# Inverse norms of queries and keys: one power on GpSimd for a logarithm and an exponential on ScalarE

## The chip, the cores and the metric

The kernel runs on the eight cores of one Trainium2 chip at once. Each core has five engines with instruction streams of their own: TensorE (PE in the profile; its weight loads are PEld), VectorE (DVE), ScalarE (ACT), GpSimd (POOL) and SyncE (SP), which here only issues transfers. They meet at semaphores. The metric is the device time of the slowest core in microseconds; before the change it was 609.02, 609.41 and 612.62 us in three runs, median 609.41 us.

## The reference, cut to what matters

The input has 4 sequences of 512 tokens with 128 channels. A linear recurrence with a normalisation comes first, then six layers of windowed attention with a feed-forward part, then one attention over the whole sequence and a gated channel mix. The change concerns the six layers, whose attention is this (16 heads of 64):

```python
def l2norm(t):
    return t / jnp.maximum(jnp.linalg.norm(t, axis=-1, keepdims=True), 1e-12)

def attn_layer(x, Wqkv, qs, ksc, Wo):
    q, k, v = jnp.split(x @ Wqkv, 3, -1)          # 16 heads of 64 each
    q = l2norm(q) * qs
    k = l2norm(k) * ksc
    # rotary: q * cos * scale + rotate_half(q) * sin * scale, k with 1 / scale
    out = local_attention(q, k, v)                # windows of 32, each sees itself and the one before
    return out @ Wo
```

Each token therefore needs, in every layer, 16 inverse norms of queries and 16 of keys: one over the root of the sum of 64 squares, with the sum held above 1e-24.

## The kernel before, in words

Two cores share a sequence: each computes all 512 tokens of the six layers and its own half of the last stages. The tokens are cut into 4 tiles of 128, the layers into 24 **slots** (a slot is one tile of one layer). The loop over `p` on each engine is a hand-written software pipeline: in round `p`, slot `p` is projected, slot `p - 1` is rotated, scaled, turned and scored, slot `p - 2` goes through the weights of its attention, and slot `p - 3` through the feed-forward part. `at(stage, s, ...)` writes a stage down if the slot exists. The order of the lines in the five loops (L584, L828, L1179, L1295 and SP's L254) is the order in which each engine works, and nothing reorders it.

The columns of a slot's projection come in six chunks of 512: `c` 0 and 1 hold the queries of eight heads each, 2 and 3 the keys, 4 and 5 the values. For a query or key chunk:

- TensorE projects it (L322 to L324); ScalarE squares it out of PSUM (`square_chunk`, L672); VectorE multiplies it with the tables of cosine and sine (`rotate`, L944 and L948).
- VectorE sums the squares (`sum_squares`, L953), and for a pair of chunks holds the sums above the bound (`guard_norms`, L958, 128x16). `which` is 0 for the pair of queries, 1 for the pair of keys.
- ScalarE makes the inverse norms (`inverse_norms`, L679 and L681): the logarithm, and the exponential of -0.5 times it.
- GpSimd adds the sine part (`add_sine`, L1256) and multiplies by the inverse norms (`scale_heads`, L1262).
- TensorE transposes the result (`turn`, L330), ScalarE copies it out of PSUM (`keep_turned`, L704), TensorE scores (L347).

The feed-forward part of slot `p - 3` runs between these. Its normalisation is a chain across engines: VectorE centers (L1006) and squares (L1011), TensorE averages (`variance`, L398), ScalarE takes the inverse root (`deviation`, L638 and L640), VectorE scales and shifts (`scale_centered`, L1015, writes `f_norm`; `shift_centered`, L1021, writes `f_x`), TensorE multiplies (`gates` and `values_of`, L404), ScalarE loads another table and takes the GELU (L725).

In the round, GpSimd's list after `add_sine` of chunk 3 is: scale 2, scale 3, add 0, scale 0, add 1, scale 1, add 2. At the end of a layer six subtractions for the next layer's split weights (`split_weights`, L1239) stand between these. A wait holds all that stands behind it on its engine.

Of the kernel before, what the change touches and what calls it, by code (L numbers as in the profile page):

```python
# [26 lines left out]
ALU = mybir.AluOpType  # L27
# [46 lines left out]
def program(nc, a, out):  # L74
    with ExitStack() as ctx:
        def sb(name, shape, dt=F32):
            return ctx.enter_context(nc.sbuf_tensor(name, shape, dt))
# [24 lines left out]
        a_mix, a_cent, a_sq, a_rstd = (sb(n, [P, P]) for n in ("a_mix", "a_cent", "a_sq", "a_rstd"))  # L102
        gate, gated = sb("gate", [P, 3, P]), sb("gated", [P, 3, P])
        decay, carry, eps = sb("decay", [P, 1]), sb("carry", [P, 1]), sb("eps", [P, 3])
        gamma, rest = sb("gamma", [P, PAIRS]), sb("rest", [P, 2])
# [49 lines left out]
        def many(name, n):  # L155
            return [sem(f"{name}{k}") for k in range(n)]
# [3 lines left out]
        squared, rotated, added, scaled, turned, kept = (many(n, 4) for n in ("squared", "rotated", "added", "scaled", "turned", "kept"))  # L160
        norm2_done, guarded, logged, rnorm_done, p_turned, p_kept, weighed, o_scaled, o_turned, o_kept, out_mm = (many(n, 2) for n in ("norm2_", "guarded", "logged", "rnorm", "p_turned", "p_kept", "weighed", "o_scaled", "o_turned", "o_kept", "out_mm"))

# [45 lines left out]
        with nc.Block() as block:  # L208
            @block.sync
            def _(sp):  # L210
# [24 lines left out]
                layer_tail(1)  # L235
                sp.wait_ge(S["set_up"], 9)

# [41 lines left out]
            def _(pe):  # L279
# [10 lines left out]
                def mixer():  # L290
# [5 lines left out]
                    nc.tensor.matmul(g, w_mix[:, C:2 * C], state, start=True, stop=True).then_inc(S["m_mm"], 1)  # L296
                    pe.wait_ge(S["set_up"], 9)

# [325 lines left out]
            def _(act):  # L624
# [48 lines left out]

                def inverse_norms(s, which):
                    two = slice(2 * which, 2 * which + 2)
                    act.wait_ge(guarded[which], s + 1)
                    for c in (2 * which, 2 * which + 1):
                        after(act, scaled[c], s - 1)
                    nc.scalar.activation(rnorm[:, s % 2, two, :], norm2[:, s % 2, two, :], ACT.Ln).then_inc(logged[which], 1)  # L679
                    act.wait_ge(logged[which], s + 1)  # L680
                    nc.scalar.activation(rnorm[:, s % 2, two, :], rnorm[:, s % 2, two, :], ACT.Exp, scale=-0.5).then_inc(rnorm_done[which], 1)  # L681

                def deviation(s):
# [12 lines left out]
                def keep_turned(s, c):  # L696
                    t, four = s % TILES, slice(4 * (c % 2), 4 * (c % 2) + 4)
                    act.wait_ge(turned[c], s + 1)

                    after(act, S["scored"], s if c < 2 else s - 2)  # L700
                    if s == 0:
                        act.wait_ge(S["set_up"], 9)
                    dst = qT[:, four, :] if c < 2 else kT[:, four, W + P * t:W + P * t + P]
                    nc.scalar.activation(dst, turn_bank[c].rearrange("p (k n) -> p k n", n=P), ACT.Copy).then_inc(kept[c], 1)  # L704
# [118 lines left out]
                for c in range(6):  # L823
                    split_weights(0, c)
                act.wait_ge(S["set_up"], 9)
                for t in range(TILES):
                    mixer_deviation(t)
                for p in range(SLOTS + BEHIND):  # L828
# [7 lines left out]
                    at(keep_probs, p - 2, 0)  # L836
                    at(inverse_norms, p - 1, 0)
                    at(keep_probs, p - 2, 1)
# [13 lines left out]
                    at(table_for_roots, p - 3)  # L852
                    at(inverse_norms, p, 1)
                    at(keep_turned, p - 1, 1)
# [14 lines left out]
            def _(dve):  # L869
# [19 lines left out]
                def mixer():  # L889
# [23 lines left out]
                    def normalise(t):  # L913
                        dve.wait_ge(S["ln_rstd"], t + 1)
                        if t == 0:
                            dve.wait_ge(S["set_up"], 9)
                        for rows, dst in halves(t):
                            nc.vector.tensor_tensor(xa[rows, dst], drive[rows, tile_of(t)], mixed[rows, tile_of(t)], ALU.mult).then_inc(S["xa_ready"], 1)
# [299 lines left out]
            def _(pool):  # L1218
                def set_up():
# [5 lines left out]
                    nc.gpsimd.memset(kT[:, :, 0:W], 0.0).then_inc(S["set_up"], 1)  # L1225
                    nc.gpsimd.memset(ones[:, :], 1.0).then_inc(S["set_up"], 1)
                    for k, value in enumerate(EPS):
                        last = nc.gpsimd.memset(eps[:, k:k + 1], value)
# [25 lines left out]
                def add_sine(s, c):  # L1254
                    pool.wait_ge(rotated[c], s + 1)
                    nc.gpsimd.tensor_tensor(qk[:, s % 2, c, :], qk[:, s % 2, c, :], sine[:, c, :], ALU.add).then_inc(added[c], 1)  # L1256

                def scale_heads(s, c):
# [36 lines left out]
                for p in range(SLOTS + BEHIND):  # L1295
                    at(rotary_table, p)
                    at(add_sine, p - 1, 3)
                    at(scale_heads, p - 1, 2)
                    split_next(p - 1, 0)
                    at(scale_heads, p - 1, 3)  # L1300
                    split_next(p - 1, 3)
                    split_next(p - 1, 1)
                    at(add_sine, p - 1, 0)
                    at(scale_heads, p - 1, 0)
                    at(add_sine, p - 1, 1)
# [84 lines left out]
```

## Time and profile before

| what | value |
|---|---|
| runs | 609.02, 609.41, 612.62 us |
| span of the profiled execution, slowest core (2) | 608.7 us |
| spans of the eight cores | 601.5 to 608.7 us |
| median of the runs over that span | 0.7 us |
| busy on core 2: PE, DVE, ACT, POOL | 531.1, 479.2, 429.6, 327.0 us |
| granted TensorE clock, mean of core 2 | 0.984 |

The profiled execution is known by its span; what lies around the span is taken as the 0.7 us to the median of the runs. A core's busy time is the sum of its instructions' times. An instruction that is held after its start counts as busy while it is held. The rows of a timeline give the start and the length of an instruction (or of several of one kind in a row); in brackets stands the idle time of the engine before it and what ended that. A row of windows gives the stretch, its length, the busy time with the number of instructions of PE, PEld, DVE, ACT and POOL in this order, the granted clock, and the share and rate of the DMA engines.

### The profile page before, as it was taken

What the parts mean: (1) busy time and instruction counts of PE and PEld (TensorE: products, weight loads), DVE (VectorE), ACT (ScalarE), POOL (GpSimd) and SP (SyncE); (2) the same over time, 40 slices, a digit from 0 to 9 for tenths busy, and PEclk for the clock granted to TensorE, in tenths of its full rate; (3) what the DMA queues carried; (4) which work ended last, traced back from release to release, by engine and by line L of the source; (5) the groups of instructions that cost most, each with busy time, mean ns of one, the idle gap of its engine ahead of it and who ended that gap; (6) DMA issues with size and microseconds to landing.
All of it is one profiled execution on the core that took longest, in us unless ns stands there. A gap on an engine that the chain in (4) does not pass through costs nothing. (4 is left out here: it accounts for less than half of the span.)

```text
span 608.7 us, 18711 instructions; the slowest of 8 cores (601.5 to 608.7 us)
## 1 busy us (share of the span) xinstructions
PE 531.1 (87%) x7284; PEld 403.7 (66%) x7284; DVE 479.2 (79%) x903; ACT 429.6 (71%) x844; POOL 327.0 (54%) x302
## 2 busy tenths in 40 slices
PE   4488998997999989899998999899998887699995
PEld 1356777775777767787777777677777754455553
DVE  3588999998799999999999999999997642322236
ACT  2356887777777788777987778887776686576653
POOL 8487676456654667645775549754542200554420
PEclk9999999999899999999999999999999999799997
DMA  8722225214251142521334223332321000000000
GB/s 173 263 62 72 71 71 167 59 40 125 70 167 46 38 141 71 167 53 50 121 83 155 72 51 117 105 116 71 72 88 33 1 2 0 0 2 1 2 1 9
DMA packets 19958, 45.74 MB, mean 75 GB/s; under 512 B 4256, under 2 KB 5664, under 8 KB 18336
## 3 DMA queue, kind: packets, MB, share of 16 engines
q1 hardware_dynamic: 19872, 44.55, 26.4%
q8 instruction: 59, 0.97, 0.7%
q14 instruction: 27, 0.22, 0.1%
HBM read 20.03 MB, written 0.13 MB: 33 GB/s over the span
## 5 line engine op out<-in xcount | busy, mean ns | idle before, releaser
L1262 POOL TENSOR_TENSOR qk<-qk,rnorm 128x512 f32<-128x512 f32 x96 | 99.4, 1043 | 127.2 <-ACT rnorm L681 124.5
L1256 POOL TENSOR_TENSOR qk<-qk,sine 128x512 f32<-128x512 f32 x96 | 123.2, 1283 | 28.3 <-DVE sine L948 28.3
L322 PE MATMUL ps_gg<-w_split,xs_high 128*128 128x512 f32 x144 | 70.2, 487 | 5.6 <-issue 2.7
L627 ACT ACT_TABLE_LOAD x53 | 68.0, 1283 | 1.7 <-PEq L1384 0.7
L944 DVE TENSOR_TENSOR qk<-ps_gg,table 128x512 f32<-128x512 f32 x96 | 63.7, 664 | 6.0 <-ACT square L672 6.0
L672 ACT ACTIVATE square<-ps_gg 128x512 f32<-128x512 f32 x96 | 54.9, 589 | 17.9 <-PE ps_gg L324 17.8
L948 DVE TENSOR_TENSOR sine<-ps_gg,table 128x512 f32<-128x512 f32 x96 | 64.7, 674 | 0.0
L953 DVE TENSOR_REDUCE norm<-square 128x8 f32<-128x512 f32 x96 | 62.8, 675 | 0.7
L324 PE MATMUL ps_gg<-w_split,xs_low 128*128 128x512 f32 x144 | 58.7, 408 | 0.0
L323 PE MATMUL ps_gg<-w_split,xs_high 128*128 128x512 f32 x144 | 58.4, 406 | 0.0
L330 PE MATMUL ps_gg<-ident,qk 128*128 128x128 f32 x384 | 56.6, 280 | 0.6 <-ACT v L694 0.3
L404 PE MATMUL ps_f<-f_x,tail 128*128 128x128 f32 (+1 forms) x288 | 38.2, 282 | 21.6 <-DVE f_x L1021 21.6
L718 ACT ACTIVATE oT<-ps_gg 128x512 f32<-128x512 f32 x48 | 28.5, 596 | 38.1 <-PE ps_gg L377 38.0
L1239 POOL TENSOR_TENSOR w_split<-raw,w_split 128x512 fp32r<-128x512 f32 x36 | 46.1, 1289 | 12.2 <-ACT w_split L654 12.2
L369 PE MATMUL ps_o<-v_block,pT 128*32 128x128 f32 x1536 | 51.9, 276 | 0.0
L404 PEld LDWEIGHTS ps_f<-f_x,tail 128*128 128x128 f32 (+1 forms) x288 | 33.0, 179 | 26.8 <-DVE f_x L1021 26.8
L369 PEld LDWEIGHTS ps_o<-v_block,pT 128*32 128x32 f32 x1536 | 39.0, 109 | 16.6 <-issue 16.4
L347 PEld LDWEIGHTS ps_s<-kT,qT 64*32 64x32 f32 x3072 | 33.7, 105 | 21.7 <-issue 18.2
L330 PEld LDWEIGHTS ps_gg<-ident,qk 128*128 128x128 f32 x384 | 41.9, 141 | 8.2 <-issue 5.6
L347 PE MATMUL ps_s<-kT,qT 64*32 64x64 f32 x3072 | 42.3, 224 | 5.4 <-issue 4.9
L387 PE MATMUL ps_f<-oT,tail 128*128 128x128 f32 x384 | 46.9, 275 | 0.0
L1107 DVE RECIPROCAL kT<-ps_f 128x257 f32<-128x257 f32 x7 | 12.4, 1768 | 41.4 <-PE ps_f L508 41.4
(191 smaller groups left out, 1205.4 us busy)
## 6 DMA issues: line engine op xcount, KB each, us to landing
v_block<-v SPq DMA_DIRECT2D x144, 128.0 KB, 2.4
raw<-in_wqkv SPq DMA_DIRECT2D x6, 1536.0 KB, 7.7
tail<-in_tail SPq DMA_DIRECT2D x6, 1045.0 KB, 8.7
v_block<-v SPq DMA_DIRECT2D x84, 64.0 KB, 2.0
raw<-in_wqkv SPq DMA_DIRECT2D x3, 512.0 KB, 8.5
qks<-in_qks SPq DMA_DIRECT2D x6, 128.0 KB, 6.2
tail<-in_last SPq DMA_DIRECT2D x1, 704.0 KB, 5.2
rope<-in_rope SPq DMA_DIRECT2D x1, 512.0 KB, 8.6
```

Of the source, the lines that this page charges most:

```text
L322: nc.tensor.matmul(g, xs_high[:, s % 2, :], weights(s, 0)[:, part], start=True, stop=False)
L324: nc.tensor.matmul(g, xs_low[:, s % 2, :], weights(s, 0)[:, part], start=False, stop=True).then_inc(projected[c], 1)
L330: last = nc.tensor.transpose(g[:, k * P:(k + 1) * P], qk[:, s % 2, c, k * P:(k + 1) * P], ident[:, :])
L347: last = nc.tensor.matmul(ps_s[W * w:W * w + W, z * CHUNK + E * pair:z * CHUNK + E * pair + 2 * W], qT[rows, pair, W * w:W * w + W], kT[ro ...
L369: last = nc.tensor.matmul(heads(o[W * w:W * w + W, P * k:P * k + P]), pT[:, 4 * g + k, W * w:W * w + W], values[:, w, 4 * g + k, :, :], st ...
L404: last = nc.tensor.matmul(f[0:size, j * P:(j + 1) * P], w1[:, lo + j * P:lo + j * P + size], f_x[:, :], start=True, stop=True, skip_group_ ...
L627: nc.scalar.preload_act_table_set(name)
L944: nc.vector.tensor_tensor(heads(qk[:, s % 2, c, :]), heads(bank_of[c]), cos, ALU.mult)
L948: nc.vector.tensor_tensor(sine[:, c, :].rearrange("p (h s f) -> p h s f", s=2, f=E // 2), swapped, sin, ALU.mult).then_inc(rotated[c], 1)
L953: nc.vector.tensor_reduce(norm2[:, s % 2, c, :], heads(square[:, c, :]), AX_X, ALU.add).then_inc(norm2_done[c // 2], 1)
L1256: nc.gpsimd.tensor_tensor(qk[:, s % 2, c, :], qk[:, s % 2, c, :], sine[:, c, :], ALU.add).then_inc(added[c], 1)
L1262: nc.gpsimd.tensor_tensor(part, part, rnorm[:, s % 2, c, :].unsqueeze(2).to_broadcast([P, 8, E]), ALU.mult).then_inc(scaled[c], 1)
```

## The change

The two activations of `inverse_norms` and their two places in ScalarE's loop go. GpSimd gets `invert_norms`: a tensor_tensor power of the guarded sums (128x16) with a tile that holds -0.5 everywhere, at two places of its loop. The tile is filled once at the start, so that the waits for the set-up count to 10. VectorE's guard stays, and so do ScalarE's table loads.

```diff
+        minus_half = sb("minus_half", [P, 2, 8])
...
-                sp.wait_ge(S["set_up"], 9)
+                sp.wait_ge(S["set_up"], 10)
...
-                def inverse_norms(s, which):
-                    two = slice(2 * which, 2 * which + 2)
-                    act.wait_ge(guarded[which], s + 1)
-                    for c in (2 * which, 2 * which + 1):
-                        after(act, scaled[c], s - 1)
-                    nc.scalar.activation(rnorm[:, s % 2, two, :], norm2[:, s % 2, two, :], ACT.Ln).then_inc(logged[which], 1)
-                    act.wait_ge(logged[which], s + 1)
-                    nc.scalar.activation(rnorm[:, s % 2, two, :], rnorm[:, s % 2, two, :], ACT.Exp, scale=-0.5).then_inc(rnorm_done[which], 1)
...
                     at(keep_probs, p - 2, 0)
-                    at(inverse_norms, p - 1, 0)
                     at(keep_probs, p - 2, 1)
...
                     at(table_for_roots, p - 3)
-                    at(inverse_norms, p, 1)
                     at(keep_turned, p - 1, 1)
...
+                    nc.gpsimd.memset(minus_half[:, :, :], -0.5).then_inc(S["set_up"], 1)
...
+                def invert_norms(s, which):
+
+                    two = slice(2 * which, 2 * which + 2)
+                    pool.wait_ge(guarded[which], s + 1)
+                    nc.gpsimd.tensor_tensor(rnorm[:, s % 2, two, :], norm2[:, s % 2, two, :], minus_half[:, :, :], ALU.pow).then_inc(rnorm_done[which], 1)
...
                     at(add_sine, p - 1, 3)
+                    at(invert_norms, p - 1, 1)
                     at(scale_heads, p - 1, 2)
...
                     at(add_sine, p - 1, 0)
+                    at(invert_norms, p - 1, 0)
                     at(scale_heads, p - 1, 0)
```

GpSimd's list for one round in the middle of a layer, before (the names behind "waits" are semaphores: `rotated2` is VectorE's sine part of chunk 2, `added2` the addition, `rnorm1` the inverse norms of the keys, `rnorm0` those of the queries, `guarded1` and `guarded0` VectorE's guard of the sums):

```order
L1256 TENSOR_TENSOR qk<-qk,sine 128x512 [waits rotated3]
L1262 TENSOR_TENSOR qk<-qk,rnorm 128x512 [waits added2,rnorm1]
L1262 TENSOR_TENSOR qk<-qk,rnorm 128x512 [waits added3,rnorm1]
L1256 TENSOR_TENSOR qk<-qk,sine 128x512 [waits rotated0]
L1262 TENSOR_TENSOR qk<-qk,rnorm 128x512 [waits added0,rnorm0]
L1256 TENSOR_TENSOR qk<-qk,sine 128x512 [waits rotated1]
L1262 TENSOR_TENSOR qk<-qk,rnorm 128x512 [waits added1,rnorm0]
L1256 TENSOR_TENSOR qk<-qk,sine 128x512 [waits rotated2]
```

The same round in the changed kernel (L1247 is its `add_sine`, L1253 its `invert_norms`, L1259 its `scale_heads`):

```order
L1247 TENSOR_TENSOR qk<-qk,sine 128x512 [waits rotated3]
L1253 TENSOR_TENSOR rnorm<-norm2,minus_half 128x16 [waits guarded1]
L1259 TENSOR_TENSOR qk<-qk,rnorm 128x512 [waits added2,rnorm1]
L1259 TENSOR_TENSOR qk<-qk,rnorm 128x512 [waits added3,rnorm1]
L1247 TENSOR_TENSOR qk<-qk,sine 128x512 [waits rotated0]
L1253 TENSOR_TENSOR rnorm<-norm2,minus_half 128x16 [waits guarded0]
L1259 TENSOR_TENSOR qk<-qk,rnorm 128x512 [waits added0,rnorm0]
L1247 TENSOR_TENSOR qk<-qk,sine 128x512 [waits rotated1]
L1259 TENSOR_TENSOR qk<-qk,rnorm 128x512 [waits added1,rnorm0]
L1247 TENSOR_TENSOR qk<-qk,sine 128x512 [waits rotated2]
```

Each power stands right ahead of the first multiplication that reads it; the other instructions keep their order.

ScalarE's list around the inverse norms of the queries, before:

```order
L713 ACTIVATE pT<-ps_gg 128x512 [waits weighed0,p_turned0]
L679 ACTIVATE rnorm<-norm2 128x16 [waits scaled1,scaled0,guarded0]
L681 ACTIVATE rnorm<-rnorm 128x16 [waits logged0]
L713 ACTIVATE pT<-ps_gg 128x512 [waits weighed1,p_turned1]
L638 ACTIVATE rstd<-ps_f,eps 128x128 [waits normed,var_done]
L640 ACTIVATE rstd<-rstd 128x128 [waits var_logged]
```

And in the changed kernel (L705 is its `keep_probs`, L639 and L641 its `inverse_root`):

```order
L705 ACTIVATE pT<-ps_gg 128x512 [waits weighed0,p_turned0]
L705 ACTIVATE pT<-ps_gg 128x512 [waits weighed1,p_turned1]
L639 ACTIVATE rstd<-ps_f,eps 128x128 [waits normed,var_done]
L641 ACTIVATE rstd<-rstd 128x128 [waits var_logged]
```

The two activations are gone, and with them a wait for VectorE's guard that stood between the two copies.

## Rows read from the trace of the kernel before

**Rows 1.** The page, part 1: busy us (share of span) xinstructions of each engine.

```profile
PE 531.1 (87%) x7284; PEld 403.7 (66%) x7284; DVE 479.2 (79%) x903; ACT 429.6 (71%) x844; POOL 327.0 (54%) x302
```

**Rows 2.** Waits, whole run: engine, tile, line, what it awaited; total us, times, longest.

```profile
POOL qk L1262 <- ACT rnorm L681: 124.5, 36, 6.7
PE ps_f L404 <- DVE f_x L1021: 21.6, 22, 1.5
```

**Rows 3.** Windows of one slot: stretch, its us, busy us (instructions) per engine, clock.

```profile
258.10:276.40 18.30, 17.09 (x282) 13.91 (x282) 17.46 (x34) 13.78 (x28) 9.82 (x9) 1.00 0.24 59
258.10:266.50 8.40, 8.09 (x191) 6.00 (x192) 8.37 (x19) 6.04 (x12) 6.50 (x6) 1.00 0.01 2
266.50:273.20 6.70, 6.68 (x53) 6.43 (x54) 6.29 (x13) 5.22 (x11) 0.35 (x1) 1.00 0.41 100
```

**Rows 4.** Timeline of VectorE in the middle of a layer: start us, length us, instruction.

```profile
257.02 1.08 DVE L1021 TENSOR_SCALAR f_x<-f_norm,cols 128x128 f32<-128x128 f32 x1
...
272.11 0.17 DVE L958 TENSOR_SCALAR norm<-norm 128x16 f32<-128x16 f32 x1
272.23 0.29 DVE L1011 TENSOR_TENSOR cent<-cent 128x128 f32<-128x128 f32 x1
...
274.00 1.28 DVE L1015 SCALAR_TENSOR_TENSOR f_norm<-cent,cols,rstd 128x128 f32<-128x128 f32 x1 [0.36 <-ACT rstd L640]
275.32 1.08 DVE L1021 TENSOR_SCALAR f_x<-f_norm,cols 128x128 f32<-128x128 f32 x1
```

**Rows 5.** Timeline of GpSimd in the same slot.

```profile
272.85 1.04 POOL L1262 TENSOR_TENSOR qk<-qk,rnorm 128x512 f32<-128x512 f32 x1 [6.37 <-ACT rnorm L681]
273.85 1.28 POOL L1256 TENSOR_TENSOR qk<-qk,sine 128x512 f32<-128x512 f32 x1
275.28 1.04 POOL L1262 TENSOR_TENSOR qk<-qk,rnorm 128x512 f32<-128x512 f32 x1
...
281.49 2.04 POOL L1262 TENSOR_TENSOR qk<-qk,rnorm 128x512 f32<-128x512 f32 x2 [0.61 <-ACT rnorm L681]
```

**Rows 6.** Timeline of TensorE in the same slot.

```profile
272.84 0.39 PE L398 MATMUL ps_f<-cent,mean_w 128*128 128x128 f32 x2
...
274.87 0.66 PE L330 MATMUL ps_gg<-ident,qk 128*128 128x128 f32 x4
276.46 1.60 PE L404 MATMUL ps_f<-f_x,tail 128*128 128x128 f32 x12 [0.93 <-DVE f_x L1021]
```

**Rows 7.** Timeline of ScalarE in the same slot.

```profile
272.31 0.22 ACT L679 ACTIVATE rnorm<-norm 128x16 f32<-128x16 f32 x1
272.56 0.22 ACT L681 ACTIVATE rnorm<-rnorm 128x16 f32<-128x16 f32 x1
...
273.26 0.37 ACT L638 ACTIVATE rstd<-ps_f,eps 128x128 f32<-128x128 f32 x1
...
275.56 0.60 ACT L704 ACTIVATE qT<-ps_gg 128x512 f32<-128x512 f32 x1 [0.62 <-PE ps_gg L330]
```

**Rows 8.** VectorE's lines, count: least, median and most ns, first and last start.

```profile
L1015 DVE SCALAR_TENSOR_TENSOR f_norm<-cent,cols,rstd x24: 352/1276/1373, 66.5 to 485.0; 128x128 f32<-128x128 f32 x24
L1021 DVE TENSOR_SCALAR f_x<-f_norm,cols x24: 286/1084/1175, 67.8 to 485.3; 128x128 f32<-128x128 f32 x24
L1011 DVE TENSOR_TENSOR cent<-cent x24: 291/291/292, 64.7 to 483.3; 128x128 f32<-128x128 f32 x24
```

**Rows 9.** GpSimd's smaller two-input groups: xcount, busy us, mean ns, idle before.

```profile
L1252 POOL TENSOR_TENSOR table<-rope,qks 128x256 f32<-128x256 f32 x24 | 17.7, 736 | 1.1 <-DMA qks<-in_qks 1.1
L1233 POOL TENSOR_TENSOR x_in<-probs 128x128 f32<-128x128 f32 x4 | 1.9, 496 | 1.3 <-ACT probs L640 1.3
```

**Rows 10.** Timelines of GpSimd and VectorE at the end of a layer.

```profile
311.70 1.32 POOL L1239 TENSOR_TENSOR w_split<-raw,w_split 128x512 fp32r<-128x512 f32 x1
312.97 1.04 POOL L1262 TENSOR_TENSOR qk<-qk,rnorm 128x512 f32<-128x512 f32 x1
...
311.93 1.18 DVE L1021 TENSOR_SCALAR f_x<-f_norm,cols 128x128 f32<-128x128 f32 x1
```

More of the change, by code:

```diff
@@ L160, in program @@
         squared, rotated, added, scaled, turned, kept = (many(n, 4) for n in ("squared", "rotated", "added", "scaled", "turned", "kept"))
-        norm2_done, guarded, logged, rnorm_done, p_turned, p_kept, weighed, o_scaled, o_turned, o_kept, out_mm = (many(n, 2) for n in ("norm2_", "guarded", "logged", "rnorm", "p_turned", "p_kept", "weighed", "o_scaled", "o_turned", "o_kept", "out_mm"))
+        norm2_done, guarded, rnorm_done, p_turned, p_kept, weighed, o_scaled, o_turned, o_kept, out_mm = (many(n, 2) for n in ("norm2_", "guarded", "rnorm", "p_turned", "p_kept", "weighed", "o_scaled", "o_turned", "o_kept", "out_mm"))
         def heads(ap, e=E):
@@ L296, in mixer @@
                     nc.tensor.matmul(g, w_mix[:, C:2 * C], state, start=True, stop=True).then_inc(S["m_mm"], 1)
-                    pe.wait_ge(S["set_up"], 9)
+                    pe.wait_ge(S["set_up"], 10)
                     def m_mean(t):
@@ L701, in keep_turned @@
                     if s == 0:
-                        act.wait_ge(S["set_up"], 9)
+                        act.wait_ge(S["set_up"], 10)
                     dst = qT[:, four, :] if c < 2 else kT[:, four, W + P * t:W + P * t + P]
@@ L824, in _ @@
                     split_weights(0, c)
-                act.wait_ge(S["set_up"], 9)
+                act.wait_ge(S["set_up"], 10)
                 for t in range(TILES):
@@ L915, in normalise @@
                         if t == 0:
-                            dve.wait_ge(S["set_up"], 9)
+                            dve.wait_ge(S["set_up"], 10)
                         for rows, dst in halves(t):
```

## The prediction, on record before the changed kernel was run

> **What bounds the kernel now.** I read the totals first. TensorE is busy for 87% of the span, VectorE for 79%, GpSimd for 54% [rows 1]; a mean over the span does not say which engine sets the pace. The list of waits comes second. Its longest entry is the one that the change aims at: GpSimd stands 124.5 us before `scale_heads`, until the exponential of the inverse norms ends on ScalarE. That GpSimd waits costs nothing by itself, so third I take the windows of one slot in the middle of a layer [rows 3]. It lasts 18.30 us, the distance of two `f_x` [rows 4]. VectorE is busy for 17.46 us of it, TensorE for 17.09, ScalarE for 13.78, GpSimd for 9.82. From the end of one `f_x` to 266.50 VectorE works for 8.37 of 8.40 us; from there to 273.20 TensorE works for 6.68 of 6.70. The timelines tell what lies between 273.2 and the next `f_x`. TensorE's `variance` ends at 272.84 + 0.39 = 273.23 [rows 6], ScalarE's root starts at 273.26 [rows 7], VectorE's `f_norm` at 274.00 and `f_x` at 275.32, which ends at 276.40 [rows 4]; TensorE, idle for 0.93 us, starts `gates` at 276.46 [rows 6]. This ring of VectorE, TensorE, ScalarE and VectorE again makes the 18.30 us. TensorE waits so 22 times, 21.6 us in all [rows 2].
>
> In this ring `f_norm` and `f_x` take far more than their work. They take 352 and 286 ns where they are quickest, but 1276 and 1084 in the median [rows 8]. The reason stands in GpSimd's timeline [rows 5]: `f_norm` starts at 274.00, 0.15 after GpSimd started an addition (273.85 to 275.13), and ends at 275.28; `f_x` follows at 275.32, just behind a multiplication (275.28 to 276.32), and ends at 276.40. Each ends about 0.1 us after the GpSimd instruction that it met. What the change does to the time is, in the main, what it does to this meeting.
>
> The Trainium skill ("SBUF — State Buffer", section "Who interferes with whom") has a rule for it: a Vector instruction with two SBUF inputs, or in a two-port mode, and a GpSimd instruction that reads SBUF exclude each other, and the one that comes second is blocked until the first has ended. The trace agrees, with 1276 ns for 352.
>
> **The change part by part.**
>
> *ScalarE loses two activations of 0.22 us, twice per slot* [rows 7]. I cost this at nothing. Before the root at 273.26 ScalarE would be free some 0.4 us earlier, but `variance` ends only at 273.23, so the root and `f_norm` stay where they are. The other pair goes from a stretch in which VectorE is the busy one [rows 3]. Should a neighbour move, this is spare time that covers it.
>
> *GpSimd's power of the keys.* Today the keys' multiplications start at 281.49, after 0.61 us of idling [rows 5]; GpSimd is thus free at 280.88. A power of d us begins about there and moves these two and the next addition by d - 0.4 or so. Behind them come 6.37 us of idling [rows 5]. For d under 5 us this costs nothing.
>
> *GpSimd's power of the queries.* VectorE's guard ends at 272.11 + 0.17 = 272.28 [rows 4]. GpSimd's multiplication started 0.07 us after the exponential ended (272.56 + 0.22 = 272.78, then 272.85) [rows 5, 7]; I take 0.1 from a signal to a start on GpSimd, and 0.15 where GpSimd waits for its own result, as between 275.13 and 275.28. So the power runs from 272.4 to 272.4 + d, scale 0 from 272.55 + d to 273.6 + d, add 1 to 274.85 + d, scale 1 from 275.0 + d to 276.05 + d. With d = 0.3 that is today's timetable.
>
> *How long is the power?* No row shows one. Below it is bounded by a plain two-input operation: 496 ns for 128 elements, 736 for 256 [rows 9], 1.04 us for 512 [rows 5]; between the first and the last that is 1.4 ns per element on 0.31 us, so 0.34 us for 16. A power is a logarithm, a product and an exponential, each a row of simple steps. At 0.023 us for a plain pass over 16 elements, 20 passes give 0.8 us, 50 give 1.5, 100 give 2.6, which I keep as the upper end. I take 1.0 us, some 30 passes: nearer to the row of 0.34 than to the upper end, since only 16 elements are worked on.
>
 No run here shows it.
>
> *What DVE meets then.* With d between 0.5 and 1.4, `f_norm` comes at 274.00 while scale 0 is still running (to 273.6 + d), not behind the start of add 1. Does VectorE get in between two GpSimd instructions that stand back to back? At the end of a layer it did [rows 10]: GpSimd's subtraction ended at 313.02, its next instruction was already shown from 312.97, and `f_x` ended at 313.11, not behind that next one. So `f_norm` ends 0.15 after scale 0, at 273.75 + d, and `f_x` meets add 1 and ends 0.09 after it, at 274.95 + d. Today it is 276.40. The gain is 1.45 - d per slot: 0.45 us with d = 1.0. TensorE can follow, since its idle 0.93 us is exactly this wait, and the `turn` ahead of it ends near 275.5 [rows 6]. It needs scale 0, which ends at 274.6, before 274.87. VectorE's following work moves with `f_x`.
>
> *The sum.* 22 slots (the count of TensorE's waits) times 0.45 is 9.9 us. The other terms are nothing, or below 0.2 us (one memset of 16 columns beside the start's transfers). From the profiled span of 608.7, with 0.7 around it to the median of 609.4: **599.5 us**.
>
> **The rivals.**
>
> *Second case: the power itself holds up `f_norm`*, with d from 1.55 to 1.95. It ends after 274.0, `f_norm` slips in behind it, `f_x` behind scale 0 at 273.75 + d. But `turn` then waits for scale 0 (273.6 + d), so that `gates` starts at about 274.25 + d instead of 276.46: a gain of 2.2 - d, 0.25 to 0.65 us in 22 slots, 595 to 604 us. For it: a power in software may well take this long.
>
> *Third case: no change*, 606 to 612 us. Either d is below 0.5, so that `f_norm` still comes behind the start of add 1, today's timetable; or d falls between 1.2 and 1.55, where 1.45 - d is next to nothing; or between 1.95 and 2.4. That GpSimd's 124.5 us of waiting become shorter is then worth nothing, as the ring does not pass there.
>
> *Fourth case: slower, through a long power.* The place is `turn` of the first query chunk. From d = 2.2 its input comes so late that `gates` starts after 276.46, and each further 0.1 us costs 22 x 0.1. With d = 3 that is 17.6 us, 627; with d = 2.6, 618. For it: nothing in the trace bounds a power from above. Against it: only 16 elements.
>
> *Fifth case: slower, through the order at the port.* The squaring of the centered values (`cent2`, two SBUF inputs) starts at 272.23 [rows 4], about 0.1 before the power can. It has always taken 291 ns, because GpSimd was idle there [rows 8]. If the power got in first, `cent2`, `variance`, the root and `f_norm` would come d later; `f_norm` would again land in add 1, and `f_x` would end at 276.1 + d: a loss of d - 0.3, with d = 1.0 15 us, 625. Against it: VectorE starts the squaring ahead of the earliest start of the power in every slot of this kind. The skill's rule above, first come first served, speaks for this case only if the power comes first.
>
> **How the numbers follow.** Chances: forecast 0.30, second case 0.16, third 0.27, fourth 0.19, fifth 0.08. The likeliest gives 599.5, with d from 0.5 to 1.2 a range of 588.5 to 604 (at d = 0.5 TensorE's 0.93 us caps the gain, 22 x 0.93 = 20.5). The range over all cases goes from 589 to 624: left out are a little at the low end and the fourth case beyond d = 2.85. About 1%, 6 us, is what a measurement of this kernel can tell from no change. Faster by more: 0.46, the first two cases. Within: 0.27. Slower: 0.27.
>
> **What would show it.** The power's row on GpSimd, with d; `f_norm` and `f_x` together near 1.95 us instead of 2.4 (in the forecast `f_norm` about 0.75 and `f_x` about 1.2); the distance of two `f_x` near 17.85 instead of 18.30; TensorE's idle time ahead of `gates` near 0.5; the squaring still at 291 ns; ScalarE some 20 us less busy, with nothing on the path for it. Wrong would be the forecast if `f_x` ended in the old place although d lies between 0.5 and 1.2 (then VectorE does not get in between), if the squaring took longer, or if another wait took up the time that `f_x` gives back.

## The result and the profile after

The changed kernel takes 637.72 us in the median of four runs (636.18, 636.51, 638.93 and 669.45), the kernel before beside it 610.47: a ratio of 1.0435, 95% interval 1.0394 to 1.0475. Runs in which one die showed a lower granted clock than the other (669.45 here, at 0.81 to 0.84) are in no ratio, here and below. It is slower by 4.35%, where 599.5 us was forecast and 624 was the upper end of the range. The profiled execution has a span of 634.4 us on its slowest core (5), against 608.7 before.

The page after, its totals, the chain that ended last, and the groups that answer to [rows 1] and [rows 8] (busy us and mean ns of one, then idle time before them; in the last three, least, median and most ns and the first and last start):

```profile
PE 546.2 (86%) x7284; PEld 415.2 (65%) x7284; DVE 472.4 (74%) x903; ACT 415.1 (65%) x748; POOL 465.8 (73%) x351
...
POOL 34%; PE 17%; issue 10%; ACT 3%; DVE 2%; POOLq 0%; ACTq 0%; DVEq 0%
...
L1253 POOL TENSOR_TENSOR rnorm<-norm,minus_half 128x16 f32<-128x16 f32 x48 | 140.1, 2918 | 35.5 <-DVE norm L948 35.3
```

```profile
L1253 POOL TENSOR_TENSOR rnorm<-norm,minus_half x48: 2902/2914/2939, 29.7 to 479.1; 128x16 f32<-128x16 f32 x48
L1005 DVE SCALAR_TENSOR_TENSOR f_norm<-cent,cols,rstd x24: 350/352/355, 70.1 to 509.4; 128x128 f32<-128x128 f32 x24
L1011 DVE TENSOR_SCALAR f_x<-f_norm,cols x24: 286/286/289, 70.5 to 509.8; 128x128 f32<-128x128 f32 x24
L1001 DVE TENSOR_TENSOR cent<-cent x24: 277/291/293, 68.4 to 507.8; 128x128 f32<-128x128 f32 x24
```

Two things stand here. A power of 16 columns takes 2.91 us, three times the 1.0 that the sum took and beyond the 2.6 kept as upper end. And `f_norm` and `f_x` are at their quickest in all 24 slots, 0.35 and 0.29 us against medians of 1.28 and 1.08 [rows 8]. The change removed the delay that the prediction spoke of, more fully than forecast, and the kernel is still 4% slower.

GpSimd is now a third of the chain. The list of waits (engine, tile, line, what it awaited; total us, times, longest) shows who waits for it:

```profile
PE ps_gg L331 <- POOL qk L1259: 47.0, 26, 3.1
```

TensorE stands 47.0 us before `turn` until `scale_heads` on GpSimd ends; the 21.6 us before `gates` [rows 2] are gone from the list. The longest waits are 3 us, so the stretches have to be read apart.

**A slot in the middle of a layer** lasts 18.26 us from `f_x` to `f_x`, where it lasted 18.30 [rows 3 and 4]. Timelines of GpSimd, VectorE and TensorE in it (start us, length us, instruction, idle time before and its end), and a window of 18.30 us:

```profile
284.46 2.93 POOL L1253 TENSOR_TENSOR rnorm<-norm,minus_half 128x16 f32<-128x16 f32 x1 [2.40 <-DVE norm L948]
287.47 1.04 POOL L1259 TENSOR_TENSOR qk<-qk,rnorm 128x512 f32<-128x512 f32 x1
...
286.10 0.35 DVE L1005 SCALAR_TENSOR_TENSOR f_norm<-cent,cols,rstd 128x128 f32<-128x128 f32 x1 [0.35 <-ACT rstd L641]
286.49 0.29 DVE L1011 TENSOR_SCALAR f_x<-f_norm,cols 128x128 f32<-128x128 f32 x1
...
288.56 0.66 PE L331 MATMUL ps_gg<-ident,qk 128*128 128x128 f32 x4 [1.54 <-POOL qk L1259]
289.06 1.49 PE L405 MATMUL ps_f<-f_x,tail 128*128 128x128 f32 x12
```

```profile
284.50:302.80 18.30, 16.74 (x284) 13.82 (x283) 16.78 (x34) 13.12 (x24) 15.60 (x12) 1.00 0.25 63
```

`f_norm` starts at 286.10, in the middle of the power (284.46 to 287.39), and takes 0.35 us. `f_x` is ready at 286.78, but `turn` and then `gates` stand behind scale 0 until 288.56. TensorE's wait has grown from 0.93 [rows 6] to 1.54 us, while its busy time fell from 17.09 [rows 3] to 16.74. What it does from `gates` to the next `turn` takes 16.2 us instead of 16.7: VectorE, which has `f_x` behind it 1.8 us before `turn` starts, no longer makes it wait 0.28 us for a sine part, and one scoring takes 0.86 instead of 1.05 us. Behind `turn`, `gates` no longer waits for `f_x`. All this balances the longer wait, and the slot is as long as before.

**The end of a layer** is where the time went. VectorE's `f_x` at the two ends of such a pair of slots before, and at its ends and in its middle after:

```profile
293.62 1.08 DVE L1021 TENSOR_SCALAR f_x<-f_norm,cols 128x128 f32<-128x128 f32 x1
330.70 1.08 DVE L1021 TENSOR_SCALAR f_x<-f_norm,cols 128x128 f32<-128x128 f32 x1
```

```profile
304.75 0.29 DVE L1011 TENSOR_SCALAR f_x<-f_norm,cols 128x128 f32<-128x128 f32 x1
324.28 0.29 DVE L1011 TENSOR_SCALAR f_x<-f_norm,cols 128x128 f32<-128x128 f32 x1
346.72 0.29 DVE L1011 TENSOR_SCALAR f_x<-f_norm,cols 128x128 f32<-128x128 f32 x1
```

The pair took 37.08 us and now takes 41.97. In its middle, GpSimd's and TensorE's timelines and two windows:

```profile
319.77 2.58 POOL L1230 TENSOR_TENSOR w_split<-raw,w_split 128x512 fp32r<-128x512 f32 x2
322.31 1.41 POOL L1247 TENSOR_TENSOR qk<-qk,sine 128x512 f32<-128x512 f32 x1
323.68 2.90 POOL L1253 TENSOR_TENSOR rnorm<-norm,minus_half 128x16 f32<-128x16 f32 x1
326.66 1.04 POOL L1259 TENSOR_TENSOR qk<-qk,rnorm 128x512 f32<-128x512 f32 x1
...
327.76 1.12 PE L331 MATMUL ps_gg<-ident,qk 128*128 128x128 f32 x4 [2.93 <-POOL qk L1259]
328.67 2.77 PE L405 MATMUL ps_f<-f_x,tail 128*128 128x128 f32 x12
```

```profile
302.70:332.40 29.70, 24.44 (x341) 19.59 (x339) 26.13 (x48) 20.68 (x39) 29.31 (x21) 0.91 0.37 92
326.00:334.00 8.00, 6.24 (x60) 4.79 (x63) 5.63 (x12) 3.98 (x8) 6.37 (x7) 0.57 0.00 0
```

GpSimd works without a pause from 302.7 to 332.4 (29.31 of 29.70 us). The query power does not start when VectorE's guard is ready, at 322.38, but when the subtractions and the addition ahead of it are done, 1.3 us later. TensorE stands idle for 2.93 us, and behind that its granted clock is 0.57 in the mean of 8 us, near the lower of its two levels (1.2 of 2.4 GHz): the twelve matmuls of `gates` take 2.77 us instead of 1.49.

**The start** is the third place. Windows over the first rounds, before and after:

```profile
28.80:65.00 36.20, 31.36 (x456) 23.31 (x457) 31.75 (x57) 22.07 (x48) 25.96 (x24) 1.00 0.29 73
```

```profile
27.60:67.80 40.20, 33.01 (x449) 24.18 (x448) 33.48 (x50) 20.43 (x35) 39.30 (x29) 0.87 0.24 61
```

GpSimd worked for 25.96 of 36.20 us and now works for 39.30 of 40.20. These rounds have no feed-forward part and are short, so that two powers hardly fit; the granted clock is 0.87 instead of 1.00.

**The account**, from `f_x` to `f_x` on the slowest core of each kernel: the first comes at 70.5 instead of 67.8 us (+2.7; the rounds begin 2.8 us earlier on that core, and from GpSimd's first addition it is +5.5); the five pairs at layer ends take 209.6 instead of 190.1 us (+19.5; before, one of them took 41.1, the others 37.1 to 37.8); ten plain distances 18.26 instead of 18.34 each (-0.8); the last three distances 47.1 instead of 44.0 (+3.1, all of it in the one of 13.7, now 16.9, in which TensorE waits 2.12 us before `turn`); behind the last `f_x` +1.2. The sum is the 25.7 us between the spans.

### The profile page after: what moved, and what is told of

Same layout as the page of the kernel before. It is cut to its first block, busy times and chain, and to the rows that moved or that the text cites. A ratio compares the mean times of both kernels' runs of the same rounds, so it can differ in the third digit from the quotient of the medians.

```text
span 634.4 us, 18620 instructions; the slowest of 8 cores (627.9 to 634.4 us)
## 1 busy us (share of the span) xinstructions
PE 546.2 (86%) x7284; PEld 415.2 (65%) x7284; DVE 472.4 (74%) x903; ACT 415.1 (65%) x748; POOL 465.8 (73%) x351
## 4 chain that ended last, share of the span: by engine, by line
POOL 34%; PE 17%; issue 10%; ACT 3%; DVE 2%; POOLq 0%; ACTq 0%; DVEq 0%
POOL rnorm L1253 13%; POOL qk L1247 11%; POOL qk L1259 8%; PE ps_gg L489 3%; PE ps_s L489 2%; POOL w_split L1230 2%; PE ps_o L501 1%; PE ps_gg L501 1%; PE ps_gg L444 1%; POOL table L1243 1%; PE ps_f L458 1%; PE ps_f L530 1%; PE ps_f L405 1%; PE ps_f L388 1%; PE ps_f L425 1%
## 5 line engine op out<-in xcount | busy, mean ns | idle before, releaser
L1253 POOL TENSOR_TENSOR rnorm<-norm,minus_half 128x16 f32<-128x16 f32 x48 | 140.1, 2918 | 35.5 <-DVE norm L948 35.3
L1247 POOL TENSOR_TENSOR qk<-qk,sine 128x512 f32<-128x512 f32 x96 | 123.2, 1284 | 4.5 <-DVE sine L938 4.5
L1259 POOL TENSOR_TENSOR qk<-qk,rnorm 128x512 f32<-128x512 f32 x96 | 99.5, 1044 | 6.5
L331 PE MATMUL ps_gg<-ident,qk 128*128 128x128 f32 x384 | 61.1, 292 | 47.0 <-POOL qk L1259 47.0
L331 PEld LDWEIGHTS ps_gg<-ident,qk 128*128 128x128 f32 x384 | 43.8, 147 | 58.5 <-POOL qk L1259 56.2
L323 PE MATMUL ps_gg<-w_split,xs_high 128*128 128x512 f32 x144 | 72.1, 500 | 5.1 <-issue 2.9
L696 ACT ACTIVATE qT<-ps_gg 128x512 f32<-128x512 f32 x48 | 28.7, 598 | 58.8 <-PE ps_gg L331 58.6
L324 PE MATMUL ps_gg<-w_split,xs_high 128*128 128x512 f32 x144 | 59.5, 413 | 0.0
L985 DVE TENSOR_TENSOR o_rows<-ps_o,rtotal 128x512 f32<-128x512 f32 x48 | 33.0, 687 | 24.2 <-PE ps_o L370 24.2
L388 PEld LDWEIGHTS ps_f<-oT,tail 128*128 128x128 f32 x384 | 44.9, 192 | 0.1
```

Of the source, the lines that this page charges most:

```text
L323: nc.tensor.matmul(g, xs_high[:, s % 2, :], weights(s, 0)[:, part], start=True, stop=False)
L331: last = nc.tensor.transpose(g[:, k * P:(k + 1) * P], qk[:, s % 2, c, k * P:(k + 1) * P], ident[:, :])
L388: last = nc.tensor.matmul(bank["f0"][:, 0:P], wo[:, pair * C:(pair + 1) * C], oT[:, pair, :], start=(pair == 0), stop=(pair == PAIRS - 1))
L1253: nc.gpsimd.tensor_tensor(rnorm[:, s % 2, two, :], norm2[:, s % 2, two, :], minus_half[:, :, :], ALU.pow).then_inc(rnorm_done[which], 1)
L1259: nc.gpsimd.tensor_tensor(part, part, rnorm[:, s % 2, c, :].unsqueeze(2).to_broadcast([P, 8, E]), ALU.mult).then_inc(scaled[c], 1)
```

## The experiments

Ratios are to runs of the kernel before on the same chip, with the 95% interval. Where a row's line number differs from the kernel above by a few, it is the same statement.

### Is it the length? A plain product, and one of the forecast length

```diff
-  nc.gpsimd.tensor_tensor(rnorm[:, s % 2, two, :], norm2[:, s % 2, two, :], minus_half[:, :, :], ALU.pow)
+  nc.gpsimd.tensor_tensor(rnorm[:, s % 2, two, :], norm2[:, s % 2, two, :], minus_half[:, :, :], ALU.mult)
```

> The changed kernel with the power replaced by a plain product of the same 16 columns on GpSimd, at the same two places; the inverse norms are left out. Theory A (the loss is the length of the power, 2.91 us): the product takes about 0.34 us, the timetable is that of the kernel before, f_norm again comes behind the start of the second addition (1.2 to 1.3 us in the median), slots 18.3 us, a pair of slots at a layer end about 37, the time 606 to 613 us. Theory B (the move itself costs, through the place in GpSimd's list and the waits there, whatever the length): over 618 us, pairs at a layer end above 38.5.

Measured: 608.6 us, ratio 0.998 (0.9949 to 1.0011). The product takes 0.23 us, `f_norm` and `f_x` 1.10 and 1.08 us in the median, a plain slot 18.18 in the mean. That the step leaves ScalarE and enters GpSimd's list costs nothing and brings nothing; this is the third case, for a short operation.

```diff
-        minus_half = sb("minus_half", [P, 2, 8])
+        minus_half, filler = sb("minus_half", [P, 2, 8]), sb("filler", [P, 2, 320])
...
-  nc.gpsimd.tensor_tensor(rnorm[:, s % 2, two, :], norm2[:, s % 2, two, :], minus_half[:, :, :], ALU.pow)
+  nc.gpsimd.tensor_tensor(filler[:, 0, :], filler[:, 1, :], filler[:, 1, :], ALU.mult)
+  nc.gpsimd.tensor_tensor(rnorm[:, s % 2, two, :], norm2[:, s % 2, two, :], minus_half[:, :, :], ALU.mult)
```

> As the kernel with the plain product, with one more product of 320 columns ahead of each, so that GpSimd works about 1.05 to 1.1 us at each place; the inverse norms are left out. This sets the forecast's length of 1.0 us. If the forecast's steps hold for such a length: f_norm about 0.7 to 0.9 us (it gets in behind the first multiplication), f_x about 1.2, a slot near 17.85 us, TensorE's idle time ahead of the gates about 0.5 us, 597 to 604 us; GpSimd's work in the two rounds around a layer end is 3.7 us less than with the power and fits again. Rival (the slot is not set by where f_norm and f_x meet GpSimd): slots stay at 18.3 us, 607 to 613 us. Rival (each product holds VectorE as the power did not): f_norm at 1.2 us or more, 610 to 620 us.

Measured: 597.78 us, ratio 0.9787 (0.9741 to 0.9834): 2.1% faster than the kernel before. Its timelines of GpSimd, VectorE and TensorE in a plain slot:

```profile
268.15 0.74 POOL L1254 TENSOR_TENSOR filler<-filler 128x320 f32<-128x320 f32 x1 [5.41 <-DVE norm L948]
268.85 0.22 POOL L1255 TENSOR_TENSOR rnorm<-norm,minus_half 128x16 f32<-128x16 f32 x1
269.15 1.04 POOL L1261 TENSOR_TENSOR qk<-qk,rnorm 128x512 f32<-128x512 f32 x1
270.15 1.32 POOL L1248 TENSOR_TENSOR qk<-qk,sine 128x512 f32<-128x512 f32 x1
...
269.80 0.54 DVE L1005 SCALAR_TENSOR_TENSOR f_norm<-cent,cols,rstd 128x128 f32<-128x128 f32 x1 [0.36 <-ACT rstd L641]
270.38 1.18 DVE L1011 TENSOR_SCALAR f_x<-f_norm,cols 128x128 f32<-128x128 f32 x1
...
271.61 1.60 PE L405 MATMUL ps_f<-f_x,tail 128*128 128x128 f32 x12 [0.30 <-DVE f_x L1011]
```

`f_norm` starts inside scale 0 and ends at 270.34, 0.15 us after it, although the addition behind scale 0 stands ready; `f_x` then meets that addition and ends 0.09 after it. These are the forecast's steps one by one. The two products take 0.92 us, the gain by 1.45 - d is 0.53 us a slot, and the plain slot measures 17.71 instead of 18.34 in the mean. With the length that the forecast took, its time comes out (599.5 forecast, 597.78 measured).

### What does the length consist of? Two powers of eight columns

```diff
-  nc.gpsimd.tensor_tensor(rnorm[:, s % 2, two, :], norm2[:, s % 2, two, :], minus_half[:, :, :], ALU.pow)
+  nc.gpsimd.tensor_tensor(rnorm[:, s % 2, 2 * which, :], norm2[:, s % 2, 2 * which, :], minus_half[:, 0, :], ALU.pow)
+  nc.gpsimd.tensor_tensor(rnorm[:, s % 2, 2 * which + 1, :], norm2[:, s % 2, 2 * which + 1, :], minus_half[:, 1, :], ALU.pow)
```

> The changed kernel with each power of 16 columns cut into two powers of 8 columns. If the 2.91 us are a price per instruction, each half takes nearly 2.9 us, GpSimd works some 140 us more, and the time goes over 690 us. If they are a price per element, each half takes about 1.5 to 1.6 us (half of 2.9 plus a few hundredths to 0.2 of an instruction's own), and the time is 638 to 650 us. As before, f_norm and f_x should be at 0.35 and 0.29 us.

Measured in a single run: 653.21 us, against 610.53 of the kernel before beside it; the profile shows the first of the two at

```profile
L1253 POOL TENSOR_TENSOR rnorm<-norm,minus_half x48: 1637/1654/1675, 32.4 to 496.1; 128x8 f32<-128x8 f32 x48
```

Eight columns take 1.65 us, sixteen 2.91: a line through these two points gives 0.16 us a column on some 0.4 per instruction. The time is 3 us above the expected 638 to 650: each pair of halves takes 3.3 us for 2.91, and of the ten plain slots, which had spare time for 2.91, five lengthen to 20.2 us and five to 18.5 to 18.7.

### Does the power hold VectorE? A product of the same length

```diff
-        minus_half = sb("minus_half", [P, 2, 8])
+        minus_half, filler = sb("minus_half", [P, 2, 8]), sb("filler", [P, 1600], BF16)
...
-  nc.gpsimd.tensor_tensor(rnorm[:, s % 2, two, :], norm2[:, s % 2, two, :], minus_half[:, :, :], ALU.pow)
+  nc.gpsimd.tensor_tensor(filler[:, :], filler[:, :], filler[:, :], ALU.mult)
+  nc.gpsimd.tensor_tensor(rnorm[:, s % 2, two, :], norm2[:, s % 2, two, :], minus_half[:, :, :], ALU.mult)
```

> As the kernel with the plain product, with one more product of 1600 columns (bf16) ahead of each, about 2.6 us, so that GpSimd works about as long as with the power, but in products of two SBUF operands; the inverse norms are left out. Theory A (the power left VectorE free because of what it does, not because of when it runs): f_norm now starts inside a product and is held to its end, 1.3 us or more in the median against 0.35 with the power, and the time is as with the power or longer, 634 to 650 us. Theory B (VectorE is never held in this place of the timetable, whatever GpSimd runs): f_norm stays at 0.35 us and the time is 634 to 640 us, as only the length counts.

Measured: 638.45 and 640.29 us, ratio 1.0479 (1.0419 to 1.0538). GpSimd's product and VectorE's `f_norm` in a plain slot, and `f_norm` over the run:

```profile
267.82 2.87 POOL L1254 TENSOR_TENSOR filler<-filler 128x1600 bf16<-128x1600 bf16 x1 [0.63 <-DVE norm L948]
...
269.48 1.37 DVE L1005 SCALAR_TENSOR_TENSOR f_norm<-cent,cols,rstd 128x128 f32<-128x128 f32 x1 [0.36 <-ACT rstd L641]
```

```profile
L1005 DVE SCALAR_TENSOR_TENSOR f_norm<-cent,cols,rstd x24: 351/1372/2783, 72.6 to 509.7; 128x128 f32<-128x128 f32 x24
```

In the same place and for as long, a product holds `f_norm` to its end (269.48 + 1.37 = 270.85, the product ends at 270.69), and a power does not. So it is what GpSimd runs, not when. The rule of the Trainium skill ("SBUF — State Buffer", "Who interferes with whom"), that two such instructions exclude each other, agrees with the 1.37 us here and with [rows 8]; for the power, also an instruction with two SBUF operands, the 0.35 us speak against it. The time is like that of the power: a plain slot takes 18.45 us for 18.26, about what GpSimd's two products ahead of scale 0 are longer than the power (0.17 us). `f_x` still ends 0.95 us before `turn` starts, and with TensorE waiting for scale 0 it does not matter much that `f_norm` is held.

### The meeting of `f_x` and GpSimd by itself

In the kernel before, one wait ahead of GpSimd's addition of the second query chunk, until `f_x` of the slot in the feed-forward part is done:

```diff
+                def after_shift(s):
+                    pool.wait_ge(S["f_x_done"], s + 1)
...
                     at(scale_heads, p - 1, 0)
+                    at(after_shift, p - 3)
                     at(add_sine, p - 1, 1)
```

> The kernel before (logarithm and exponential on ScalarE, no power) with one wait more on GpSimd: ahead of the addition of chunk 1 it waits until f_x is done. Theory of the ring and the port, as in the prediction: f_norm and f_x then meet no GpSimd instruction, 352 and 286 ns, f_x ends 1.7 us earlier, and TensorE's idle 0.93 us ahead of gates goes: 17.4 us per slot instead of 18.3, 588 to 592 us. Rival (f_norm's and f_x's time is hidden, or GpSimd's later addition and scale 1 hold up the second turn): within 1% of 609 us.

Measured: 580.67 us, ratio 0.9501 (0.9471 to 0.9530), 5% faster than the kernel before and 57 us faster than the changed one. Timelines of VectorE and GpSimd, then the window of one slot:

```profile
259.67 0.35 DVE L1015 SCALAR_TENSOR_TENSOR f_norm<-cent,cols,rstd 128x128 f32<-128x128 f32 x1 [0.36 <-ACT rstd L640]
260.06 0.29 DVE L1021 TENSOR_SCALAR f_x<-f_norm,cols 128x128 f32<-128x128 f32 x1
...
260.42 1.28 POOL L1256 TENSOR_TENSOR qk<-qk,sine 128x512 f32<-128x512 f32 x1 [0.87 <-DVE f_x L1021]
```

```profile
260.06:276.73 16.67, 16.62 (x290) 13.78 (x286) 15.83 (x33) 13.60 (x29) 9.82 (x9) 1.00 0.28 74
```

GpSimd idles 0.87 us for it, of more than 6 that it has to spare, and VectorE's pair takes 0.64 us instead of 2.36. The slot falls from 18.30 to 16.67 us, in which TensorE works for 16.62: the ring of [rows 4 to 7] is no longer the bound. The time came out below the expected range, which had taken TensorE's 0.93 us of waiting as all that could be gained; the slot gave back 1.63.

### Which of the two powers costs what?

One pair stays on ScalarE, the other is inverted by a power. First the queries alone, in the kernel before (with the tile of -0.5 and `invert_norms` as in the change):

```diff
-                    at(inverse_norms, p - 1, 0)
...
+                    at(invert_norms, p - 1, 0)
                     at(scale_heads, p - 1, 0)
```

> The power on GpSimd for the queries alone; the keys' inverse norms go back to ScalarE's logarithm and exponential, at their old place. Theory A (GpSimd's list is overfull at the five layer ends, where two powers of 2.91 us and six subtractions stand in it; in the plain slots the late turn is paid back by the freed f_norm and f_x): without the keys' power the list ahead of the queries' power is 2.9 us shorter, so the layer ends lose nearly nothing; plain slots near 18.3 us; 611 to 616 us. Theory B (each slot pays for the queries' power, since it stands ahead of the first turn): the loss stays, 630 us or more.

And the keys alone:

```diff
-                    at(inverse_norms, p, 1)
...
+                    at(invert_norms, p - 1, 1)
                     at(scale_heads, p - 1, 2)
```

> The power for the keys alone; the queries' inverse norms stay on ScalarE. Theory A: the power lies in GpSimd's idle time of 6.4 us in plain slots, and at a layer end it takes the 2.1 us that are idle there, so scale 0 comes about 0.9 us later; plain slots 18.3 us with f_norm still held; 608 to 613 us. Theory B: 609 us as well. Under both, f_norm stays near 1276 ns in plain slots; if it falls to 352, the keys' power and not the queries' freed it.

Measured: power of the queries alone 620.05 us, 1.0134 (1.0092 to 1.0175); of the keys alone 621.97, 1.0146 (1.0094 to 1.0198). Neither lies where it was expected. The keys' power, costed at nothing, costs about as much as the queries'. With the queries' power `f_norm` is free (0.35 us), with the keys' it is not:

```profile
L1015 DVE SCALAR_TENSOR_TENSOR f_norm<-cent,cols,rstd x24: 350/1278/1396, 70.3 to 493.8; 128x128 f32<-128x128 f32 x24
```

A plain slot is 18.26 us with the one and 18.34 with the other. The pairs at layer ends go to 37.8 us with the queries' power and to 38.6 with the keys', with both to 39.7 or more, depending on the core. From GpSimd's first addition to the first `f_x` the one costs 1.3 us and the other 3.7, and the loss in the last slots (17.0 us for 13.7) comes with the queries' power alone. 0.0134 and 0.0146 together are less than 0.0435; that the two compete for the same stretch of GpSimd would explain it.

Why the keys' power lengthens a layer end, where the work of GpSimd would still fit, stands in its trace. VectorE in the kernel before, then GpSimd and VectorE with the keys' power, in the first slot of such a pair (`xs_low` prepares the next projection and stands ahead of the guard):

```profile
307.96 0.29 DVE L936 TENSOR_TENSOR xs_low<-xa,xs_high 128x128 fp32r<-128x128 f32 x1
```

```profile
312.31 2.51 POOL L1240 TENSOR_TENSOR w_split<-raw,w_split 128x512 fp32r<-128x512 f32 x2
314.77 1.33 POOL L1257 TENSOR_TENSOR qk<-qk,sine 128x512 f32<-128x512 f32 x1
...
313.66 1.31 DVE L936 TENSOR_TENSOR xs_low<-xa,xs_high 128x128 fp32r<-128x128 f32 x1
315.20 0.93 DVE L958 TENSOR_SCALAR norm<-norm 128x16 f32<-128x16 f32 x1
```

Before, GpSimd is idle when these two come (2.06 us ahead of scale 0), and they take 0.29 and 0.17 us. The keys' power pushes the subtractions and the addition into them: `xs_low` ends 0.15 us after the subtractions, the guard 0.03 after the addition. That is 1.8 us more work for VectorE ahead of `f_norm`, and the slot takes 19.87 us for 18.31. It is the meeting of the prediction again, with other operations.

### Is GpSimd overfull at the layer ends? Another order, and less work

The six subtractions of the weights' low halves behind the queries' multiplication instead of around the power:

```diff
-                    split_next(p - 1, 0)
                     at(scale_heads, p - 1, 3)
                     split_next(p - 1, 3)
-                    split_next(p - 1, 1)
                     at(add_sine, p - 1, 0)
                     at(invert_norms, p - 1, 0)
                     at(scale_heads, p - 1, 0)
                     at(add_sine, p - 1, 1)
-                    split_next(p - 1, 5)
+                    split_next(p - 1, 0)
                     at(scale_heads, p - 1, 1)
+                    split_next(p - 1, 1)
                     at(add_sine, p, 2)
+                    split_next(p - 1, 5)
                     split_next(p - 1, 4)
```

> The changed kernel with GpSimd's subtractions for the next layer's weights of chunks 0 and 1 moved from ahead of the queries' addition and power to behind them, and chunk 3 behind scale 3. Theory A: at a layer end the queries' power starts 2 us earlier, TensorE's idle time before the first turn falls from 2.9 to about 1 us and the granted clock of the stretch behind it stays at 1.0: each of five layer ends wins 3.5 to 4.5 us, 616 to 621 us in all. Theory B: nothing changes in the plain slots, 636 us.

Measured: 638.63 us, 1.0449 (1.0409 to 1.0488), no gain. TensorE's waits for `turn` around the same layer end, and the window of its first slot:

```profile
327.97 0.66 PE L331 MATMUL ps_gg<-ident,qk 128*128 128x128 f32 x4 [1.65 <-POOL qk L1259]
...
342.31 0.66 PE L331 MATMUL ps_gg<-ident,qk 128*128 128x128 f32 x4 [1.36 <-POOL qk L1259]
343.36 1.06 PE L331 MATMUL ps_gg<-ident,qk 128*128 128x128 f32 x4 [0.39 <-POOL qk L1259]
```

```profile
303.00:332.00 29.00, 24.80 (x388) 20.00 (x391) 26.53 (x53) 22.88 (x44) 26.10 (x19) 1.00 0.35 106
```

The first slot is mended: 1.65 us of waiting for 2.93, clock 1.00. But the subtractions then stand before the next round's keys, which TensorE waits for at 342.31 and 343.36, and the clock falls there instead: 0.87, 0.50 and 0.78 in the three windows of 2 us from 342 to 348. This pair takes 41.9 us as before, the shortest of the five 40.3. The wait and the lower clock moved, and neither went away.

The work itself is too long: in a plain slot GpSimd works for 15.60 us, in two of them for 31.2, and six subtractions of 1.29 make it 38.9, against the 37.1 that the pair lasted before. No order brings that under 37.1 unless part of it goes over into the plain slots, where GpSimd still idles for 2.40 us; no run tried this.

So the work was cut: the subtractions of the later layers on 16 columns instead of 512.

```diff
-                    part = slice(c * CHUNK, (c + 1) * CHUNK)
+                    part = slice(c * CHUNK, (c + 1) * CHUNK if i == 0 else c * CHUNK + 16)
```

> The changed kernel, power and all, with the six subtractions at each of the five layer ends cut from 512 to 16 columns (most low halves of the later layers' weights are left out), which takes about 5.7 us of work from GpSimd at each layer end. Theory A (around a layer end GpSimd has more work than the two rounds are long, and the clock falls behind the wait that this makes): the pairs of slots there fall from about 40.5 to 37 us or less, 612 to 621 us; what is left of the loss stands at the start and in the last slots. Theory B (the first multiplication of the queries comes late by the power alone, whatever else GpSimd does): pairs stay at 39.5 or more, 631 to 638 us.

Measured: 617.96 us, 1.0127 (1.0087 to 1.0167). The cut subtractions, and `f_x` around the same layer end:

```profile
L1230 POOL TENSOR_TENSOR w_split<-raw,w_split 128x16 fp32r<-128x16 f32 x30 | 6.5, 224 | 4.8 <-ACT w_split L655 4.8
```

```profile
297.24 0.29 DVE L1011 TENSOR_SCALAR f_x<-f_norm,cols 128x128 f32<-128x128 f32 x1
334.36 0.29 DVE L1011 TENSOR_SCALAR f_x<-f_norm,cols 128x128 f32<-128x128 f32 x1
```

With 31.2 + 6 x 0.22 = 32.5 us of work the pair is back at 37.12 us (37.08 before), powers and all; the five together take 189.6 us (190.1 before). TensorE's wait for `turn` in its middle is 1.52 us as in a plain slot, and the clock is 1.00 around it: the long wait and the lower clock went together. Of the 4.35%, 1.3% are left: the start and the last slots, which this edit does not touch.

## Why the prediction was wrong

- **The step that failed: the power's length.** The sum took 1.0 us, "nearer to the row of 0.34 than to the upper end"; measured are 2.91, above the upper end of 2.6. The argument "only 16 elements" was the wrong way round: the price is 0.16 us for each of these columns, a hundred times the 1.4 ns that a product takes per element. No row of the trace bounded it from above, and the text said so of the fourth case but cut the range at d = 2.85.
- **The ring, the meeting at the port, the slipping in: right.** The product of 0.92 us showed each of these steps and the time; `fx_wait` took the meeting away and gained 5%. Too small was the cap that the text set, "TensorE's 0.93 us" a slot (and 22 x 0.93 under 609.4 is 588.9, not the 588.5 given): without the meeting the slot became 1.63 us shorter.
- **ScalarE at nothing: right.** The plain product, with the two activations gone, gave 0.998. In the changed kernel ScalarE is 14.5 us less busy, where some 20 were expected.
- **The keys' power at nothing: wrong.** In a plain slot it holds: GpSimd still idles for 2.40 us. But the 6.37 us of idling were read in one plain slot, and the sum multiplied that slot by 22. Only ten distances are plain. The layer ends, the first rounds and the last slots have their own limits, and with both powers GpSimd has 38.9 us of work in 37.1. The keys' power alone costs 1.46%: 3.7 us at the start, and 1.6 us at a layer end, where it pushes GpSimd's work into VectorE's.
- **The fourth case, "slower, through a long power": right in its side and in its place, wrong in its sum.** TensorE does wait at `turn` of the first query chunk. By 22 x (2.91 - 2.2) it would have been 15.6 us, 625. In plain slots none of it came: VectorE goes on ahead of `turn`, 1.8 us with the power and still 0.95 with the long product, and TensorE's work in the slot took 16.74 instead of 17.09 us. The whole loss, 25 us, lies in the other stretches, which the case did not price. So with the right length the prediction would have had the right sign, by a sum over the wrong slots.
- **The second case, "the power itself holds up `f_norm`": wrong.** It runs through the power in 0.35 us. **The fifth, through the port's order: wrong** too, the squaring stays at 0.29 us.

What stays open: why a power leaves VectorE free where a product does not, and how much of the loss at the start and at the layer ends is the lower clock, which was not measured by itself.

## What to carry to other kernels

Price a function on a new engine by the row of that function, and where there is none, let the range reach to where the next limit bites; a small tile is no argument when the price goes by the column. Spare time read in one stage holds for that stage: add up an off-path engine's work in the fullest stretch, which here was the layer end, before giving it more. And where two engines are seen to hold each other up, first try to move one of them by a single wait: here that brought 5%, with all the work left where it was.

## What the runs showed of the hardware

- A GpSimd power of 128 rows takes 1.65 us for 8 columns and 2.91 for 16; a product of 16 takes 0.23, one of 320 0.73, one of 1600 in bf16 2.86.
- `f_norm` on VectorE, which a GpSimd product holds up, runs at once through a GpSimd power: 0.35 us inside the power, 1.37 inside a product of the same length.
- The holding did not all vanish with the change. VectorE's busy time fell by 6.8 us, though `f_norm` and `f_x` lost 38; its guard of the sums, which for the keys of a plain slot is off the path, now meets GpSimd's additions:

```profile
L948 DVE TENSOR_SCALAR norm<-norm 128x16 f32<-128x16 f32 x48 | 35.8, 746 | 0.8
```

  It was 241 ns in the mean before.
